# Pieces of seven products spaced 3, 5, 6, 8, 10, 12, 13, and row statistics of three pairs on ScalarE

## The diff under test

The seven-product pieces are 10, 12, 13 in the first pair (before 9, 11, 13), 3, 5, 6, 8, 10, 12, 13 in the second and third (before every odd one from 3 to 13) and 3, 5, 6, 8, 10 in the fourth (before 3, 5, 7, 9, 11): 22 instead of 20. Six forms of x instead of five are made in the first pair. VectorE forms the sums of a piece behind the low part of the piece before it, where that piece is one of seven products, or is the plain one behind two such. The statistics of the first three pairs are no longer `bn_stats` on VectorE: ScalarE sums each row in an in-place copy, VectorE turns that into the mean, ScalarE sums the squares around the mean, and VectorE turns that into the variance. Variance, root and normalization come two to three pieces later. To make room, `f_raw` and the raw weight lie in parts of `z`, and the weight is loaded a second time, into an adjacency buffer, for the last rows; its split moves to piece 11 of the first pair.

```diff
--- before.py
+++ after.py
@@ -33,10 +33,10 @@
...
 F4, F5, F6, F7 = range(4)
-SEVEN = ((9, 11, 13), (3, 5, 7, 9, 11, 13), (3, 5, 7, 9, 11, 13), (3, 5, 7, 9, 11))
-FORMED = (5, 7, 9, 11, 13, 3)
+SEVEN = ((10, 12, 13), (3, 5, 6, 8, 10, 12, 13), (3, 5, 6, 8, 10, 12, 13), (3, 5, 6, 8, 10))
+FORMED = (5, 6, 8, 10, 12, 13, 3)
 LATE = FORMED[-1]
@@ -46,13 +46,18 @@
...
 SUM_AT = 3
-STATS_AT = 4
-VAR_AT = 5
-RSTD_AT = 6
-NORM_AT = 7
+ROW_SUMS_AT = 4
+MEAN_AT = 6
+SQUARES_AT = 6
+VAR_AT = 8
+ROOT_AT = 8
+RSTD_AT = 9
+NORM_AT = 9
 HALF = ROW_TILES // 2
-XT_AT = (10, 6, 6, 6)
-W_LOAD_AT = 11
+XT_AT = (12, 6, 6, 6)
+W_LOAD_AT = 10
+W_AT = 11
 DRAIN = 2
@@ -96,6 +101,12 @@
...
+def sums_late(q, k):
+    return k - 1 in SEVEN[q] or (k - 2 in SEVEN[q] and k - 3 in SEVEN[q])
 SEVENS = [(q, k) for q in range(PAIRS) for k in SEVEN[q]]
@@ -119,19 +130,23 @@
...
         z = sb("z", [P, BLOCKS, COLS])
-        f_raw = sb("f_raw", [P, 4, P])
+        f_raw = z[:, BLOCKS - 1, :].rearrange("p (b f) -> p b f", b=4)
         shared = adj_sum
-        w_raw = sb("w_raw", [P, HALVES * C])
+        w_first = z[:, BLOCKS - 2, :]
+        w_again = adj_raw[:, ((PAIRS - 1) * PIECES + LAST) % RAW, 0, :]
         w_hi = sb("w_hi", [P, HALVES * C], F32R)
...
         stats = sb("stats", [P, ROW_TILES, 6])
+        squared = [idle[:, i * C:(i + 1) * C] for i in range(2)]
         mean_sum = sb("mean_sum", [P, ROW_TILES])
...
         between = sb("between", [P, ROW_TILES])
+        row_sum, minus_mean, row_squares = between, mean_diff, squares
         var_eps = sb("var_eps", [P, ROW_TILES])
...
@@ -235,6 +253,10 @@
...
                 sp.dma_start(rows_x[:, r:r + 2, :], x_v[:, q * ROW_TILES + r:q * ROW_TILES + r + 2, :]).then_inc(rows_landed, 16)
+            def load_weight(place):
+                sp.dma_start(place.rearrange("p (h f) -> p h f", h=HALVES),
+                             weight.rearrange("(h p) f -> p h f", p=P)).then_inc(w_landed, 16)
@@ -263,8 +285,7 @@
...
                                      .broadcast_to((P, 1))).then_inc(t_landed, 16)
-                        sp.dma_start(w_raw[:, :].rearrange("p (h f) -> p h f", h=HALVES),
-                                     weight.rearrange("(h p) f -> p h f", p=P)).then_inc(w_landed, 16)
+                        load_weight(w_first)
                     if q > 0 and k < 2:
@@ -275,11 +296,17 @@
...
                             sp.wait_ge(lo_made, LO[q - 1, "z"])
+                        if q == 0 and k == XT_AT[q] + BLOCKS - 2:
+                            sp.wait_ge(w_lo_made, 1)
+                        if q < 2 and k == XT_AT[q] + BLOCKS - 1:
+                            sp.wait_ge(f_lo_made, len(FORMED) - 1 + q)
                         sp.dma_start(z[:, k - XT_AT[q], :], xt[q, :, k - XT_AT[q], :]).then_inc(xt_landed, 16)
...
                 load_rows(PAIRS - 1, r)
+            sp.wait_ge(lo_made, LO[PAIRS - 1, LAST])
+            load_weight(w_again)
...
@@ -350,6 +377,20 @@
...
                 nc.scalar.activation(shared[:, 0, :], joint(q)[:, 0, :], ACT.Copy).then_inc(p1_kept, 1)
+            def row_sums(q, rows):
+                for r in rows:
+                    act.wait_ge(sum_made, q * BLOCKS + r // 2 + 1)
+                    nc.scalar.activation(rows_x[:, r, :], rows_x[:, r, :], ACT.Copy,
+                                         accum_out=row_sum[:, r:r + 1]).then_inc(row_sums_made, 1)
+            def squares_around_mean(q, rows):
+                act.wait_ge(minus_mean_made, q + 1)
+                for r in rows:
+                    if q * ROW_TILES + r >= 2:
+                        act.wait_ge(row_squares_made, q * ROW_TILES + r - 1)
+                    nc.scalar.activation(squared[r % 2], rows_x[:, r, :], ACT.Square, bias=minus_mean[:, r:r + 1],
+                                         accum_out=row_squares[:, r:r + 1]).then_inc(row_squares_made, 1)
@@ -385,16 +426,20 @@
...
                         keep_p1(q)
-                    if k == XT_AT[q] + BLOCKS:
+                    if q == 0 and k == W_AT:
+                        act.wait_ge(w_landed, 16)
+                        nc.scalar.activation(w_hi[:, :], w_first, ACT.Copy).then_inc(w_hi_made, 1)
+                    if k == min(XT_AT[q] + BLOCKS, PIECES - 1):
                         scale_xt(q)
...
                         continue
-                    if q == 1 and k == 0:
-                        act.wait_ge(w_landed, 16)
-                        nc.scalar.activation(w_hi[:, :], w_raw[:, :], ACT.Copy).then_inc(w_hi_made, 1)
                     if k == Z_AT:
                         z_high(q - 1)
-                    if k == RSTD_AT:
+                    if k in (ROW_SUMS_AT, ROW_SUMS_AT + 1):
+                        row_sums(q - 1, range((k - ROW_SUMS_AT) * HALF, (k - ROW_SUMS_AT + 1) * HALF))
+                    if k in (SQUARES_AT, SQUARES_AT + 1):
+                        squares_around_mean(q - 1, range((k - SQUARES_AT) * HALF, (k - SQUARES_AT + 1) * HALF))
+                    if k == ROOT_AT:
                         root(q - 1)
@@ -493,6 +538,7 @@
...
                     dve.wait_ge(rows_landed, ROW_TILES // 2 * 16)
+                    dve.wait_ge(lo_made, LO[0, "z"])
                 else:
...
@@ -583,21 +629,33 @@
...
-                dve.wait_ge(stats_made, q * ROW_TILES + rows.stop)
+                dve.wait_ge(stats_made, rows.stop)
                 nc.vector.tensor_tensor(mean_sum[:, rows], stats[:, rows, 1], stats[:, rows, 4],
...
                                                in1=stats[:, rows, 5], op0=ALU.add, op1=ALU.add).then_inc(moments_made, 1)
-                dve.wait_ge(moments_made, (n + 1) * 3)
+                dve.wait_ge(moments_made, 3)
                 nc.vector.scalar_tensor_tensor(out=between[:, rows], in0=mean_diff[:, rows], scalar=0.25,
                                                in1=mean_diff[:, rows], op0=ALU.mult, op1=ALU.mult).then_inc(between_made, 1)
-                dve.wait_ge(between_made, n + 1)
+                dve.wait_ge(between_made, 1)
                 nc.vector.scalar_tensor_tensor(out=var_eps[:, rows], in0=squares[:, rows], scalar=1.0 / C,
...
-            def scale_and_shift(n, rows=slice(0, ROW_TILES)):
+            def mean(q):
+                dve.wait_ge(row_sums_made, (q + 1) * ROW_TILES)
+                nc.vector.tensor_scalar(minus_mean[:, :], row_sum[:, :], -1.0 / C, 0.0, ALU.mult,
+                                        ALU.add).then_inc(minus_mean_made, 1)
+            def variance_of_squares(q):
+                dve.wait_ge(row_squares_made, (q + 1) * ROW_TILES)
+                nc.vector.tensor_scalar(var_eps[:, :], row_squares[:, :], 1.0 / C, EPS, ALU.mult,
+                                        ALU.add).then_inc(var_made, 1)
+            def scale_and_shift(n, centre, factor, rows=slice(0, ROW_TILES)):
@@ -611,7 +669,7 @@
...
                 dve.wait_ge(rstd_made, n + 1)
-                nc.vector.scalar_tensor_tensor(out=shift[:, rows], in0=mean_sum[:, rows], scalar=-0.5,
+                nc.vector.scalar_tensor_tensor(out=shift[:, rows], in0=centre[:, rows], scalar=factor,
                                                in1=rstd[:, rows], op0=ALU.mult, op1=ALU.mult).then_inc(shift_made, 1)
@@ -626,14 +684,22 @@
...
                         x_low(k)
+                    if q > 0 and k == MEAN_AT:
+                        mean(q - 1)
+                    if q > 0 and k == VAR_AT:
+                        variance_of_squares(q - 1)
+                    if q > 0 and k == RSTD_AT:
+                        scale_and_shift(q - 1, minus_mean, 1.0)
                     if q == 0 and k + 1 in FORMED and k + 1 != LATE:
...
                         x_forms(LATE)
-                    if k + 1 in SEVEN[q]:
+                    if k + 1 in SEVEN[q] and not sums_late(q, k + 1):
                         form_sums(q, k + 1)
...
                         low(q, k)
+                    if k + 1 in SEVEN[q] and sums_late(q, k + 1):
+                        form_sums(q, k + 1)
                     if q == PAIRS - 1 and k == LAST:
@@ -650,26 +716,19 @@
...
                     if q == 0:
-                        if k == XT_AT[q] + BLOCKS - 1:
+                        if k == W_AT:
+                            dve.wait_ge(w_hi_made, 1)
+                            nc.vector.tensor_tensor(w_lo[:, :], w_first, w_hi[:, :].bitcast(F32),
+                                                    ALU.subtract).then_inc(w_lo_made, 1)
                             dve.wait_ge(t_landed, 16)
...
                         continue
-                    if q == 1 and k == 0:
-                        dve.wait_ge(w_hi_made, 1)
-                        nc.vector.tensor_tensor(w_lo[:, :], w_raw[:, :], w_hi[:, :].bitcast(F32),
-                                                ALU.subtract).then_inc(w_lo_made, 1)
                     if k == Z_AT:
...
                         sums(q - 1)
-                    if k == STATS_AT:
-                        statistics(q - 1)
```

(18 more changed lines are left out.)

## What the kernel has to compute

```python
def gnn(x, adj, t, weight):              # x 4096x256, adj 4096x4096, weight 256x256, t one number
    support = x @ weight
    return (1.0 - t) * support + t * (adj @ support)

def layernorm(x, eps=1e-5):
    m, v = mean(x, axis=-1), var(x, axis=-1)
    return (x - m) / sqrt(v + eps)

out = layernorm(x + gnn(x, adj, t, weight))     # all in float32
```

## The kernel as it stood

| | |
|---|---|
| time, median of 3 (lowest, highest) | 372.23 us (372.1, 372.32) |
| the profiled execution's own time | 372.43 us |
| span in its profile | 370.6 us |
| TensorE matmuls (PE) busy | 363.5 us (98%), 1710 matmuls |
| VectorE (DVE) busy | 319.7 us (86%), 360 instructions |
| ScalarE (ACT) busy | 203.5 us (55%), 189 instructions |
| row statistics on VectorE, `bn_stats` | 32 x 0.41 us, 11.0 us |
| moments, variance, scale and shift on VectorE, one pair | about 10 instructions of 0.17 to 0.19 us |
| reciprocal to shift, second pair | from 125.67 to 126.59 us |
| idle of TensorE inside the pairs | none that the waits show |
| granted TensorE clock, mean | 0.997 of full |

### Profiler output for the unedited kernel

How to read it: one execution, slowest core, us unless ns; L and a number is a source line. 1 busy time by engine, 2 the same in 40 slices (tenths; PEclk the granted TensorE clock), 3 DMA queues, 4 the chain that set the end, 5 groups by cost and what they waited for, 6 DMA issues and landing times.

```text
span 370.6 us, 4277 instructions
## 1 busy us (share of the span) xinstructions
PE 363.5 (98%) x1710; PEld 303.5 (82%) x1710; DVE 319.7 (86%) x360; ACT 203.5 (55%) x189; POOL 0.2 (0%) x4
## 2 busy tenths in 40 slices
PE   8999999999999999999999999999999999999993
PEld 4888888888898888888888888888889888888892
DVE  4788999989999998858999997985998998869586
ACT  5768637772736787454443597553263458654012
POOL 0000000000000000000000000000000000000000
PEclk9999999999999999999999999999999999999998
DMA  7998888578364685586634668569346458684002
GB/s 212 394 404 335 305 273 304 183 258 297 126 243 155 242 331 179 217 311 253 226 115 149 255 248 311 194 212 347 134 193 229 168 203 324 213 285 168 2 0 113
DMA packets 19667, 84.42 MB, mean 228 GB/s; under 512 B 2240, under 2 KB 3008, under 8 KB 11712
## 3 DMA queue, kind: packets, MB, share of 16 engines
q1 hardware_dynamic: 18496, 79.70, 59.7%
q10 hardware_dynamic: 1152, 4.46, 3.1%
HBM read 79.95 MB, written 4.19 MB: 227 GB/s over the span
## 4 chain that ended last, share of the span: by engine, by line
PE 98%; DVE 1%; issue 0%; DVEq 0%; ACT 0%; ACTq 0%
PE banks L745 86%; PE banks L815 5%; PE banks L779 5%; PE banks L740 1%; PE banks L875 1%; PE banks L856 0%; DVE rows_x L712 0%; DVE stats L582 0%; DVE rows_x L685 0%; DVE last_std L726 0%; DVEq L105 0%; ACT last_half_std L424 0%; DVE idle L617 0%; DVE last_moments L717 0%; DVE last_rstd L730 0%
## 5 line engine op out<-in xcount | busy, mean ns | idle before, releaser
L745 PE MATMUL banks<-adj_lo,x_hi 128*128 128x512 f32 (+1 forms) x400 | 153.1, 383 | 0.0
L745 PE MATMUL banks<-adj_hi,x_hi 128*128 128x512 f32 (+1 forms) x400 | 153.1, 383 | 0.0
L745 PE MATMUL banks<-adj_hi,x_lo 128*128 128x512 f32 (+1 forms) x400 | 153.1, 383 | 0.0
L484 DVE TENSOR_TENSOR adj_lo<-adj_raw,adj_hi 128x2048 fp32r<-128x2048 f32 x57 | 129.9, 2286 | 19.0 <-ACT adj_hi L312 15.1
L312 ACT ACTIVATE adj_hi<-adj_raw 128x2048 fp32r<-128x2048 f32 x39 | 74.4, 1914 | 39.7 <-PE banks L745 21.5
L745 PEld LDWEIGHTS banks<-adj_lo,x_hi 128*128 128x128 f32 x400 | 75.2, 188 | 14.7
L745 PEld LDWEIGHTS banks<-adj_hi,x_hi 128*128 128x128 f32 x400 | 75.2, 188 | 14.6
L745 PEld LDWEIGHTS banks<-adj_hi,x_lo 128*128 128x128 f32 x400 | 75.2, 188 | 14.6
L314 ACT ACTIVATE adj_hi<-adj_raw 128x1024 fp32r<-128x1024 f32 x20 | 21.2, 1060 | 35.9 <-PE banks L745 35.6
L320 ACT ACTIVATE adj_hi<-adj_sum 128x1536 fp32r<-128x1536 f32 x20 | 29.9, 1493 | 15.6 <-PE banks L745 15.6
L489 DVE TENSOR_TENSOR adj_lo<-adj_sum,adj_hi 128x1536 fp32r<-128x1536 f32 x20 | 35.0, 1752 | 1.2 <-ACT adj_hi L320 1.2
(11 more groups left out here) (88 smaller groups left out, 301.5 us busy)
## 6 DMA issues: line engine op xcount, KB each, us to landing
adj_raw<-adj_cols SPq DMA_DIRECT2D x59, 1024.0 KB, 4.9
rows_x<-x_rows SPq DMA_DIRECT2D x31, 256.0 KB, 5.9
z<-x_cols SPq DMA_DIRECT2D x16, 256.0 KB, 5.1
adj_raw<-adj_cols SPq DMA_DIRECT2D x12, 256.0 KB, 7.0
out<-rows_x ACTq DMA_DIRECT2D x3, 1024.0 KB, 4.2
adj_raw<-adj_cols SPq DMA_DIRECT2D x4, 512.0 KB, 8.7
out<-rows_x ACTq DMA_DIRECT2D x1, 768.0 KB, 3.3
rows_x<-x_rows ACTq DMA_DIRECT2D x2, 128.0 KB, 4.5
```

Of the source, the lines that this page charges most:

```text
L484: nc.vector.tensor_tensor(adj_lo[:, s, :, :], adj_raw[:, n % RAW, :, :], adj_hi[:, s, :, :].bitcast(F32), ALU.subtract).then_inc(lo_made, 1)
L745: mm = nc.tensor.matmul(ps, wp, ap[:, s, b, cols], start=(first and i == 0), stop=(last and i == 2))
```

## A guess before measuring

TensorE was taken to bound the kernel, nearly without a gap. 372.2 - 1.4 (matmuls saved) + 5.3 (chain waits, three pairs) + 1.1 (piece 11, two pairs) = 377.2 us, 8 in 10 between 373.2 and 380.0.

## Timing with the edit

Slower: a run takes 0.94% more time than it did.

| | before | after |
|---|---|---|
| time, median (lowest, highest) | 372.32 us (372.1, 372.73) | 375.86 us (375.69, 376.07) |
| ratio to before, 95% interval | | 1.0094 [1.0083, 1.0105] |
| span of the profiled execution | 370.6 us | 374.1 us |
| matmuls, busy | 1710, 363.5 us | 1704, 362.9 us |
| VectorE instructions, busy | 360, 319.7 us | 340, 320.8 us |

What follows compares the result with a forecast made beforehand.

Steps and rivals of the forecast that it cites:

- The gain of the missing matmuls: On TensorE, two more seven-product pieces each save three matmuls, 0.68 us, so 1.36 us in all if TensorE never waits.
- Equal totals, worse order: On VectorE, 4.3 us per further seven-product piece and 3.3 us of statistics removed per pair about cancel; the order does not.
- The chain from the end of piece 4 to the low part of piece 9: Second pair, ScalarE and VectorE: ends about 145.2, TensorE wants piece 9 at 143.3; 5.3 us of waits over three pairs.
- The cost of an accumulating activation: ScalarE's statistics: if accumulating activations cost more than a normalization, each pair loses up to a microsecond more.
- A further wait at piece 11: Piece 11 behind the sums of 12, whose transfer starts only when piece 9 is split: another 0.6 us in two pairs.
- The side not forecast: VectorE and ScalarE overlap the chain 2 us better, TensorE stays unbroken: 370.9 us; chance of faster 0.13.

## Afterwards

### Why the prediction was right, and where it was not

The forecast was 377.2 us (373.2 to 380.0), slower with a chance of 0.82; the kernel takes 375.86 us, 0.94% more than before.

- **The gain of the missing matmuls: right.** Three matmuls fewer in two pairs at 0.227 us were put at 1.36 us. With the sums of piece 8 formed ahead of the low part of piece 7, and nothing else of the change altered, the kernel ran without a wait in 371.04 us (ratio to before 0.9966 [0.9953, 0.9979]), and a pair took 88.06 us where it had taken 88.74.
- **Equal totals, worse order: right.** The forecast said that VectorE's added sums and the statistics taken from it about cancel, but that the order of its list gets worse. VectorE's busy time went from 319.7 to 320.8 us, and TensorE came to wait for it. VectorE had idle gaps of 1.56 and 1.05 us ahead of the low parts of pieces 7 and 8. The kernel with the sums of piece 8 moved has the same 320.8 us and no wait, so the order was at fault and not the load.
- **The chain from the end of piece 4 to the low part of piece 9: right in its members, 0.7 us too late at its end.** In the second pair it was to end at 145.2 us, 1.7 to 1.9 us after TensorE wants piece 9, and to cost 5.3 us over three pairs. It ended at 144.49, and TensorE went on at 144.53, 1.51 us late, and lost 0.13 us more behind the wait. That makes 1.64 us; the other two pairs lost 1.66 and 1.7 us, so 5.0 us in all. Two of the terms were too large: the variance, counted with scale and shift at 1.1 us, was made in VectorE's gap ahead of low part 8, and the rest took 0.92 us; the four squares, put at 2.06 us after four normalizations, took 1.96. That 5.0 lies so close to 5.3 is in part luck, as the forecast had no term for the 0.13 us behind each wait.
- **The cost of an accumulating activation: the feared case did not come.** The forecast left open that it costs more than a normalization, up to a microsecond more per pair. The durations are 0.40 us for a row's sum, 0.49 for its squares, 0.59 for its normalization. These have none, one (a bias) and two (bias and scale) operands with a value per partition. The Trainium skill, page "ScalarE: Activation LUTs", section "What ACT_TABLE_LOAD costs", states that each such operand adds about 93 ns; the trace agrees (401, 493, 589 ns). The reading of the accumulator, 0.19 us on its own line, does not lengthen the step from one row to the next (0.40 and 0.49 us).
- **A further wait at piece 11, 0.6 us in two pairs: wrong, and most of the distance to the measured time (1.1 of 1.3 us).** It was to come from the sums of piece 12, whose blocks are loaded only when piece 9 is split. The term that failed is the time of that transfer. The forecast gives no figure for it; from its other figures some 6 us behind the end of low part 9 follow, by an estimate (low part 9 at 145.2, piece 11 wanted 45 matmuls of 0.227 us later, 0.6 us of wait, less 2.6 for the sums and 2.2 for low part 11). In the trace VectorE began the sums of 12 at 149.24, after a wait of 0.89 us for the transfer, 4.8 us behind the end of low part 9. Low part 11 ended at 154.1, and TensorE started piece 11 at 154.87, without a wait. This is not only because TensorE was itself late: in the kernel with the sums of piece 8 moved ahead, where it was not late, low part 11 ended 1.2 us before TensorE came to piece 11 (152.1 and 153.31).
- **The side not forecast, 370.9 us if the sums of piece 8 or 10 were ready before their turn:** that is what the kernel with the sums of 8 moved ahead did, at 371.04 us. It was named rightly. It did not come by itself: VectorE stood idle for 1.56 us ahead of low part 7, with these sums listed behind it.

**The main cause of the 0.9%** (372.32 to 375.86 us) is the place of one group of instructions: the sums of piece 8 stand behind the low part of the plain piece 7. There they make ScalarE wait 2.0 us for them, and VectorE 1.05 us for ScalarE, and each of the last three pairs passes the delay on to TensorE at piece 9. Forming these sums ahead of low part 7, by taking away the second clause of `sums_late`, turned 375.86 us into 371.04 us. The clause applies only where two seven-product pieces stand in a row and a plain one follows, so only with the new spacing: with the old spacing and 20 seven-product pieces, and all else as changed, the kernel took 372.56 us without a wait. The statistics on ScalarE matter in both directions:

| new spacing | sums of 8 behind low part 7 | sums of 8 ahead of it |
|---|---|---|
| statistics on VectorE | 374.68 us | 374.97 us |
| statistics on ScalarE | 375.86 us (the change) | 371.04 us |

The two times in the upper row don't differ beyond the noise (ratios to before 1.0065 [1.0049, 1.0082] and 1.0085 [1.0059, 1.0111]). The move of the statistics makes the gap of VectorE into which the sums fit; with VectorE full the wait only goes from piece 9 to piece 7 (2.2 us in the second pair). Where the gap is not used, the move costs 1.2 us. Part of this is shown: four squares stand ahead of the high part of piece 7, and moving them behind it gave back 0.6 us per pair, 374.27 us. The rest probably lies in scale and shift, which now stand in the chain at piece 9 (0.9 us); no run moved them alone.

One forecast on the way fell far: with the statistics back on VectorE 379.5 us were expected and 374.68 measured. It carried the second pair's load over to the third and fourth, where TensorE waited only 0.3 us each. Only in the second pair does VectorE also make the forms of x that piece 3 needs, 1.8 us, and that pair took 1.8 us longer than the third (90.49 and 88.70 us).

### What to carry to other kernels

When an engine hands blocks back and forth with another, lay out the chain between two moments that the bottleneck fixes, here the release of a slot and the piece that needs the result, with the durations of the profile; a total of busy time says nothing of it. In each such chain look for an idle gap of one engine that is followed by a wait of its partner for this engine's next item: that item belongs in the gap. And when two edits are made together, measure both apart and together: here the move of the statistics cost 1.2 us with the late sums and gained 3.9 us with the early ones.

### What the runs showed that was not expected

A wait of TensorE costs more than it shows. Timeline of TensorE in the changed kernel, around the wait:

```profile
142.79 0.39 PE L804 MATMUL banks<-adj_hi,f_lo 128*128 128x512 f32 x1
144.53 0.50 PE L804 MATMUL banks<-adj_hi,x_hi 128*128 128x512 f32 x1 [1.35 <-DVE adj_lo L529]
144.87 0.39 PE L804 MATMUL banks<-adj_lo,x_hi 128*128 128x512 f32 x1
145.10 0.40 PE L804 MATMUL banks<-adj_hi,x_lo 128*128 128x512 f32 x1
...
191.59 0.28 PE L874 MATMUL banks<-w_hi,adj_hi 128*128 128x256 f32 x1
```

The wait is listed as 1.35 us, but the next start is 1.51 us late. The list counts from the end of the last record (142.79 and 0.39 us make 143.18), while without a wait the next matmul would have started at 143.02, before that end. Then the first matmul keeps its successor waiting 0.34 us instead of 0.227, and a few that follow take 0.23. From 144.53 to the next projection at 191.59 these add up to 0.13 us. So a listed wait costs some 0.3 us more than it says, and with a short wait that is much of the cost: with the statistics back on VectorE and the early sums, a pair with 0.45 us listed lost 0.74 us (88.80 us against 88.06), and with the squares behind the high part of piece 7, 0.8 us listed cost 1.1 us (89.14 us against 88.06). The granted clock was 1.00 of full from 143 to 150 us, so it has no part in this. The weights for the first matmul behind the wait are loaded only from 144.53 on, together with it:

```profile
144.53 0.19 PEld L804 LDWEIGHTS banks<-adj_hi,x_hi 128*128 128x128 f32 x1 [1.77 <-DVE adj_lo L529]
144.64 0.19 PEld L804 LDWEIGHTS banks<-adj_lo,x_hi 128*128 128x128 f32 x1
```

The load for the second matmul starts at 144.64, ahead of its matmul at 144.87, and so do those behind it. Whether this is what makes the first step longer, and why the pace stays a little lower for some matmuls, was not tried.
